# Expert tiles: square root and reciprocal in place of a power, the cast moved, 39 tiles

### What does this kernel compute?

```python
def _moe(x, Wg, W1, b1, W2, b2):
    xf = x.reshape(S * B, D)
    idx = jnp.argmax(xf @ Wg.T, axis=-1)
    out = jnp.zeros_like(xf)
    for e in range(E):                      # E = 8 experts, D = 128, DF = 512
        m = (idx == e)[:, None].astype(xf.dtype)
        h = jax.nn.relu(xf @ W1[e] + b1[e])
        out = out + m * (h @ W2[e] + b2[e])
    return out.reshape(S, B, D)
y = _layer_norm(x + _mha(x, Wqkv, bqkv, Wo, bo), g1, be1)
z = _layer_norm(y + _moe(y, Wg, W1, b1, W2, b2), g2, be2)   # (v - mu) * rsqrt(var + EPS) * g + b
...
x = _layernorm(x + _L0_ffn_ref(x, ...), axis=-1)            # (v - m) / sqrt(v + eps)
```

### Which lines change?

The power on GpSimd is replaced by a square root on ScalarE (`deviation`) and a reciprocal on DVE (`rstd`). The cast of row numbers to m_orow moves from the first norm to the second, behind m_rg. The scatter runs three pairs behind. The fortieth tile, which never holds rows, is left out: the last pair has one tile. Edits that only turn `range(2)` into `range(tiles(n))` are cut, with slices that follow from them.

```diff
+    USED = NG + E - 1
...
-        mhalf = sb("m_mhalf", [P, 4])
+        sd = sb("m_sd", [P, 4])
...
+        def tiles(n):
+
+            return min(2, USED - 2 * n)
...
-            def rstd(n):
-                pool.wait_ge(s_ve, 2 * n + 1 if n < NTP else 2 * NTP)
-                if n >= 2:
-                    pool.wait_ge(s_rb, n - 1)
-                if n >= 3:
-                    pool.wait_ge(s_fo, 2 * n - 4)
-                nc.gpsimd.tensor_tensor(rs[:, n % 2], ve[:], mhalf[:], ALU.pow).then_inc(s_rs, 1)
...
-            for n in range(NTP + 4):
+            for n in range(NTP + 3):
                 if n < NTP:
                     add_bias(n)
-                if 1 <= n <= NTP + 1:
-                    rstd(n - 1)
-                if n >= 4:
-                    scatter(n - 4)
+                if n >= 3:
+                    scatter(n - 3)
...
             def first_norm(n):
...
-                if n >= OQ:
-                    dve.wait_ge(s_out[n % LQ], 32 * (n // LQ - 1))
-                nc.vector.tensor_copy(orow[:, n % OQ], rows[:, n % RL, :, XC]).then_inc(s_ix, 1)
                 dve.wait_ge(s_ra, n + 1)
                 if n >= 1:
-                    dve.wait_ge(s_rs, n)
+                    dve.wait_ge(s_sd, n)
...
+            def rstd(n):
+                dve.wait_ge(s_sd, n + 1)
+                if n >= 3:
+                    dve.wait_ge(s_fo, 2 * n - 4)
+                used = slice(0, 4 if n >= 1 else 2)
+                nc.vector.reciprocal(rs[:, n % 2, used], sd[:, used]).then_inc(s_rs, 1)
+                dve.wait_ge(s_rs, n + 1)
...
             def second_norm(n):
...
-                dve.wait_ge(s_rs, n + 1)
+                dve.wait_ge(s_rl[n % RL], rows_loaded(n))
+                if n >= OQ:
+                    dve.wait_ge(s_out[n % LQ], 32 * (n // LQ - 1))
+                nc.vector.tensor_copy(orow[:, n % OQ, 0:tiles(n)], rows[:, n % RL, 0:tiles(n), XC]).then_inc(s_ix, 1)
+                rstd(n)
                 if n >= 1:
                     last_shift(n - 1)
...
+            def deviation(n):
+                act.wait_ge(s_ve, 2 * n + 1 if n < NTP else 2 * NTP)
+                if n >= 1:
+                    act.wait_ge(s_rs, n)
+                used = slice(0, 4 if n >= 1 else 2)
+                nc.scalar.activation(sd[:, used], ve[:, used], ACT.Sqrt).then_inc(s_sd, 1)
...
             for n in range(-2, NTP + 3):
                 if n + 2 < NTP:
                     pair_copy(n + 2)
+                if 1 <= n <= NTP + 1:
+                    deviation(n - 1)
                 if 0 <= n + 1 < NTP:
                     relu(n + 1)
                 if n >= 3:
```

More of the change, by code:

```diff
@@ L1505, in build_moe @@
         s_gate = sem("m_gate_passed")
-        s_k = sem("m_consts")
         s_rl = [sem(f"m_rows_loaded{k}") for k in range(RL)]
@@ L1519, in build_moe @@
         s_rs = sem("m_rstd")
+        s_sd = sem("m_deviation_ready")
         s_rg = sem("m_scaled")
@@ L1527, in build_moe @@
         block = ctx.enter_context(nc.Block())
+        def tiles(n):
+            return min(2, USED - 2 * n)
         def rows_loaded(n):
-            return 32 * (n // RL) + 32
+            return 32 * (n // RL) + 16 * tiles(n)
         def w1_loaded(n):
-            return 32 * (n // LQ) + 32
+            return 32 * (n // LQ) + 16 * tiles(n)
         def two_pairs(table, n, engine, limit):
@@ L1552, in load @@
                     sp.wait_ge(s_rb, n - RL + 1)
-                for k in range(2):
+                for k in range(tiles(n)):
                     sp.dma_start(rows[:, n % RL, k], ysort_d[bass.ds(rs_of[k], P), :]).then_inc(s_rl[n % RL], 16)
@@ L1570, in _ @@
         def _(pool):
-            nc.gpsimd.memset(mhalf[:], -0.5).then_inc(s_k, 1)
-            nc.gpsimd.memset(ve[:], 1.0).then_inc(s_k, 1)
-            pool.wait_ge(s_k, 2)
             def add_bias(n):
@@ L1579, in add_bias @@
                     pool.wait_ge(s_ra, n - 1)
-                nc.gpsimd.tensor_tensor(yb[:, n % 2], rows[:, n % RL, :, 0:DM], w1s[:, n % LQ, :, B2:B2 + DM],
+                nc.gpsimd.tensor_tensor(yb[:, n % 2, 0:tiles(n)], rows[:, n % RL, 0:tiles(n), 0:DM],
+                                        w1s[:, n % LQ, 0:tiles(n), B2:B2 + DM],
                                         ALU.add).then_inc(s_yb, 1)
-            def rstd(n):
-                pool.wait_ge(s_ve, 2 * n + 1 if n < NTP else 2 * NTP)
-                if n >= 2:
-                    pool.wait_ge(s_rb, n - 1)
-                if n >= 3:
-                    pool.wait_ge(s_fo, 2 * n - 4)
-                nc.gpsimd.tensor_tensor(rs[:, n % 2], ve[:], mhalf[:], ALU.pow).then_inc(s_rs, 1)
             def scatter(n):
@@ L1593, in scatter @@
                 pool.wait_ge(s_ix, n + 1)
-                pool.wait_ge(s_fo, 2 * n + 2)
+                pool.wait_ge(s_fo, 2 * n + tiles(n))
                 if n >= LQ:
@@ L1602, in scatter @@
                         oob_is_err=False).then_inc(s_out[n % LQ], 16)
-            for n in range(NTP + 4):
+            for n in range(NTP + 3):
                 if n < NTP:
                     add_bias(n)
-                if 1 <= n <= NTP + 1:
-                    rstd(n - 1)
-                if n >= 4:
-                    scatter(n - 4)
+                if n >= 3:
+                    scatter(n - 3)
             for q in range(LQ):
-                pool.wait_ge(s_out[q], 32 * len(range(q, NTP, LQ)))
+                pool.wait_ge(s_out[q], sum(16 * tiles(n) for n in range(q, NTP, LQ)))
         @block.vector
         def _(dve):
-            dve.wait_ge(s_k, 2)
             def stats(n, src, st, s_st, mv, s_mv, ve_of):
-                for t in range(2):
+                for t in range(tiles(n)):
                     nc.vector.bn_stats(st[:, t], src[:, t]).then_inc(s_st, 1)
-                dve.wait_ge(s_st, 2 * n + 2)
+                dve.wait_ge(s_st, 2 * n + tiles(n))
                 dve.sem_inc(s_gate, 1)
-                for t in range(2):
+                for t in range(tiles(n)):
                     nc.vector.bn_aggr(mv[:, t], st[:, t]).then_inc(s_mv, 1)
-                dve.wait_ge(s_mv, 2 * n + 2)
-                nc.vector.tensor_scalar(ve_of, mv[:, :, 1], EPS, None, ALU.add).then_inc(s_ve, 1)
+                dve.wait_ge(s_mv, 2 * n + tiles(n))
+                nc.vector.tensor_scalar(ve_of, mv[:, 0:tiles(n), 1], EPS, None, ALU.add).then_inc(s_ve, 1)
             def first_norm(n):
@@ L1631, in first_norm @@
                 dve.wait_ge(s_yb, n + 1)
-                nc.vector.tensor_tensor(ra[:], pO[n % 2][:, 0:2 * DM].rearrange("p (k d) -> p k d", k=2), yb[:, n % 2],
-                                        ALU.add).then_inc(s_ra, 1)
-                if n >= OQ:
-                    dve.wait_ge(s_out[n % LQ], 32 * (n // LQ - 1))
-                nc.vector.tensor_copy(orow[:, n % OQ], rows[:, n % RL, :, XC]).then_inc(s_ix, 1)
+                nc.vector.tensor_tensor(ra[:, 0:tiles(n)],
+                                        pO[n % 2][:, 0:tiles(n) * DM].rearrange("p (k d) -> p k d", k=tiles(n)),
+                                        yb[:, n % 2, 0:tiles(n)], ALU.add).then_inc(s_ra, 1)
                 dve.wait_ge(s_ra, n + 1)
                 if n >= 1:
-                    dve.wait_ge(s_rs, n)
-                stats(n, ra, sta, s_sta, mva, s_mva, ve[:, 0:2])
+                    dve.wait_ge(s_sd, n)
+                stats(n, ra, sta, s_sta, mva, s_mva, ve[:, 0:tiles(n)])
+            def rstd(n):
[5 more added lines that the diff above has]
+                dve.wait_ge(s_rs, n + 1)
             def last_shift(n):
@@ L1648, in second_norm @@
             def second_norm(n):
-                for t in range(2):
+                for t in range(tiles(n)):
                     nc.vector.scalar_tensor_tensor(rg[:, t], ra[:, t], mva[:, t, 0:1], g2b[:], ALU.subtract,
                                                    ALU.mult).then_inc(s_rg, 1)
-                dve.wait_ge(s_rs, n + 1)
+                dve.wait_ge(s_rl[n % RL], rows_loaded(n))
[3 more added lines that the diff above has]
+                rstd(n)
                 if n >= 1:
                     last_shift(n - 1)
-                dve.wait_ge(s_rg, 2 * n + 2)
+                dve.wait_ge(s_rg, 2 * n + tiles(n))
                 if n >= 2:
@@ L1665, in second_norm @@
                     dve.wait_ge(s_sh, n)
-                stats(n, rb[:, n % 2], stb, s_stb, mvb, s_mvb, ve[:, 2:4])
+                stats(n, rb[:, n % 2], stb, s_stb, mvb, s_mvb, ve[:, 2:2 + tiles(n)])
             for n in range(NTP):
@@ L1670, in _ @@
                 second_norm(n)
-            dve.wait_ge(s_rs, NTP + 1)
+            rstd(NTP)
             last_shift(NTP - 1)
@@ L1680, in pair_copy @@
                     act.wait_ge(s_h, 2 * n - 2)
-                nc.scalar.copy(yT[:, n % 2].rearrange("p k t -> p (k t)"), pT[n % 2][:, 0:2 * P]).then_inc(s_yc, 1)
```

(7 more changed lines are left out.)

### What did one profiled run look like?

One profiled execution on the slowest core, in us unless ns is written; L12 is line 12 of the kernel. 1 busy time (PEld: TensorE's weight loads), 2 busy tenths in 40 slices (PEclk: granted clock), 3 DMA queues, 4 the chain that ended last, 5 costly groups with the idle time before them and its releaser, 6 DMA issues. The chain is left out here.

```text
span 891.8 us, 12166 instructions
## 1 busy us (share of the span) xinstructions
PE 651.6 (73%) x2817; PEld 393.5 (44%) x2817; DVE 700.3 (79%) x1370; ACT 423.7 (48%) x832; POOL 634.6 (71%) x446
## 2 busy tenths in 40 slices
PE   3577796896986886868958666478888883399860
PEld 1332343333334323325423233267777772398760
DVE  4599999999989999999999993157777766077772
ACT  1757465573583573664655432143343320267751
POOL 3769799798797896996997993414555556047785
PEclk9888798997998999988989988599888865599985
DMA  6424444453343444442443500221112401567620
GB/s 167 167 96 145 141 141 145 125 170 144 108 155 128 153 144 134 129 168 101 153 144 123 170 26 15 54 62 49 60 63 72 130 25 66 195 215 235 202 98 19
DMA packets 60324, 107.90 MB, mean 121 GB/s; under 512 B 12824, under 2 KB 34662, under 8 KB 60274
## 3 DMA queue, kind: packets, MB, share of 16 engines
q1 hardware_dynamic: 56882, 100.43, 34.8%
q0 software_dynamic: 2816, 6.37, 2.0%
q10 hardware_dynamic: 576, 0.53, 0.2%
HBM read 83.00 MB, written 11.63 MB: 106 GB/s over the span
## 5 line engine op out<-in xcount | busy, mean ns | idle before, releaser
L348 POOL TENSOR_TENSOR hc<-hb,cR 128x1024 f32<-128x1024 f32 x128 | 299.9, 2353 | 58.6 <-DVE hb L620 55.7
L735 PE MATMUL pY<-hc,ident 128*128 128x512 f32 x512 | 259.3, 647 | 49.4 <-POOL hc L348 45.4
L456 ACT ACTIVATE pA<-delta,aneg 128x512 f32 (+1 forms) x256 | 173.8, 690 | 166.5 <-DVE hb L620 155.1
L735 PEld LDWEIGHTS pY<-hc,ident 128*128 128x128 f32 x512 | 100.9, 205 | 200.6 <-issue 117.8
L620 DVE TENSOR_TENSOR_SCAN hb<-pA,bt 128x512 f32<-128x512 f32 x144 | 167.2, 1202 | 0.4
L620 DVE TENSOR_TENSOR_SCAN hb<-pA,btp 128x512 f32<-128x512 f32 x112 | 135.5, 1210 | 10.4 <-ACT pA L456 9.0
L341 POOL TENSOR_TENSOR btp<-dtu,bR 128x1024 f32<-128x1024 f32 x56 | 131.9, 2355 | 5.7 <-ACT dtu L422 5.7
L608 DVE TENSOR_TENSOR bt<-pU,bR 128x1024 f32<-128x1024 f32 x72 | 86.2, 1198 | 1.2 <-ACT dtu L422 1.2
L694 PE MATMUL pre<-xnT,wtap 128*128 (+1 forms) x128 | 65.4, 661 | 3.2 <-DVE delta L574 2.1
L1087 POOL TENSOR_TENSOR a_rs<-a_ve,a_mhalf 128x2 f32<-128x2 f32 x16 | 11.5, 720 | 70.4 <-DVE a_ve L1290 70.4
L1689 ACT ACTIVATE m_hT<-m_pH,m_w1s 128x128 f32<-128x128 f32 x160 | 43.6, 382 | 10.6 <-PE m_pH L1728 10.1
(11 more groups left out here) (198 smaller groups left out, 1128.2 us busy)
## 6 DMA issues: line engine op xcount, KB each, us to landing
bR<-bc_rows SPq DMA_DIRECT2D x64, 512.0 KB, 4.7
cR<-bc_rows SPq DMA_DIRECT2D x64, 512.0 KB, 3.9
m_w1s<-w1x SPq DMA_DIRECT2D x40, 322.0 KB, 3.0
m_rows<-ysort SPq DMA_DIRECT2D x40, 130.0 KB, 2.7
x_grouped<-x SPq DMA_DIRECT2D x64, 32.0 KB, 1.9
a_xg<-x_grouped SPq DMA_DIRECT2D x16, 128.0 KB, 2.1
w1x<-in_L_ffn_W SPq DMA_DIRECT2D x8, 256.0 KB, 3.3
w<-in_L_ffn_W SPq DMA_DIRECT2D x8, 256.0 KB, 3.7
```

The costliest lines, as they stand in the source:

```text
L348: nc.gpsimd.tensor_tensor(hc[:, n % HCB], hb[:, n % 4], cR[:, n // 2 % RQ, n % 2].unsqueeze(1).to_broadcast([P, H, L]), ALU.mult).then_inc ...
L456: nc.scalar.activation(pA[:, h], at(delta, i, off=h * L), ACT.Exp, scale=aneg[:, h, n:n + 1]).then_inc(s_a, 1)
L735: mm = nc.tensor.matmul(pY[:, h], ident[:], hc[:, n % HCB, h], start=(n == 0), stop=False)
```

### How fast was the old version?

| what | value |
|---|---|
| median of 3 runs | 889.98 us (887.47 to 891.51) |
| the profiled execution | 893.57 us, span 891.8 us |
| busy over the span: PE, DVE, ACT, POOL | 73%, 79%, 48%, 71% |
| one pair of expert tiles, from one m_rb to the next (832.47 to 837.26 us) | 4.79 us |
| first m_ra and last scatter of the expert tiles, starts | 780.89 and 885.93 us |

### Did it help?

The kernel now needs 2.2% more time.

The change makes the kernel slower: 909.77 us (909.32 to 910.06, 4 runs) against 890.67 us (887.47 to 891.51, 4 runs), a ratio of 1.0221 with a 95% interval of 1.0194 to 1.0248.

| | before | after |
|---|---|---|
| span of the profiled execution | 891.8 | 907.5 |
| first m_ra starts | 780.89 | 776.39 |
| last scatter ends | 886.90 | 902.62 |
| the stage, between these two | 106.0 | 126.2 |
| m_rb of pair 1 to m_rb of pair 17 (16 periods) | 77.5 (4.85 each) | 104.7 (6.54 each) |

A forecast was written before the change was run, and what follows sets the result against it. The prediction took the expert tiles to bound the kernel, through a loop of DVE, square root, relus and finals: 890 + 28 (loop) + 1 (table load) - 8 (end) = 911 us, 902 to 920 in 8 of 10 cases.

The forecast's parts named there:

- The loop: Expert tiles: m_rb waits for final(n-2) behind square root and relus; period 6.54 us against 4.79, +28 us over some 16 pairs.
- The end: Last pairs and scatters: backlog of at most one tile behind the last final, and one tile less; 8 us off.
- The table load: ScalarE: one more table load adds up to 1.3 us, entered in the sum as 1.
- TensorE's clock: Expert tiles: TensorE has slack at 6.5 us a pair; a lower clock in its gaps could raise the time, unsized.
- The other side: Expert tiles: ScalarE early enough that m_rb doesn't wait; period near 4.4 us, about 875 us; any faster result given 0.06.

### Why was the prediction right?

**The main cause.** Moving the reciprocal square root from GpSimd to ScalarE put the square root of pair n ahead of the relus of pair n+2 and of the last step of pair n-2 in ScalarE's program. VectorE can write m_rb of pair n only when that last step has read the buffer. So two finals and eight relus, which had been done well ahead, came into the loop of every pair. VectorE idled 32.0 us for it, and the period went from 4.85 to 6.54 us. Moving only the finals ahead of the square root brought the kernel from 909.8 to 877.0 us. A third buffer of m_rb, with ScalarE's order left alone, brought it to 885.2. Adding to the kernel before only a wait of ScalarE for the same input at the same place, with no square root in it, took that from 891.8 to 930.6. The cause is shown from both sides.

**The loop.** The prediction gave 6.54 us a pair: 3.13 on VectorE, 0.2 for the square root, 2.18 relus, 0.88 finals, 0.15 hand-overs. A pair whose loop nothing disturbed measured 6.37: 3.19, 0.14 until the relus start, 2.15, 0.76 and 0.13. The mean of 16 pairs was 6.54, as forecast, and that is luck: the sum of the loop was about 0.2 us too long, and a term that it lacked made it up. In six of the 16 pairs GpSimd's add lay upon the m_ve that the square root waits for, and m_ve took 0.42 to 0.78 us in place of 0.17, 2.7 us more in all. Three pairs (from 782.89, 815.37 and 842.08 us) hold a further stop of VectorE of 0.36 us that the profile doesn't explain, and the last pair of the 16 is about 1 us shorter, with four relus only. One of the six, in which m_ve takes 0.77 us:

```profile
825.37 0.75 POOL L1581 TENSOR_TENSOR m_yb<-m_rows,m_w1s 128x256 f32<-128x256 f32 x1
825.38 0.77 DVE L1617 TENSOR_SCALAR m_ve<-m_mva 128x2 f32<-128x2 f32 x1
```

The step gave 28 us for some 16 pairs, counted from a quiet pair of 4.79 us before; against the mean of 4.85 measured were 27.2.

**The end.** The prediction took 8 us off for the last pairs and the end, with a backlog of at most one tile behind the last final. That step failed in part: three scatters still started behind the last final, because the finals of the last three pairs, five tiles, came within 3.6 us (894.82 to 898.40), and scatters start 1.28 us apart. From the last m_rb to the end the kernel gained 4.2 us, and the last two periods, which no longer have relus in the loop, gave 1.1: 5.3 in place of 8. The start of the stage, for which the sum had no gain, gave 1.7 (from the first m_ra to the second pair's m_rb 8.2 us before, 6.5 after). So the stage grew by 27.2 - 5.3 - 1.7 = 20.2 us where 28 + 1 - 8 = 21 was forecast; that the total came so close is in part luck.

**The table load.** The change needs one more load of ScalarE's function table, for the square root, which was put at up to 1.3 us. It takes 1.28 us but starts while VectorE is at its first statistics, and the first square root comes about 0.3 us later than it would without it (0.36 us behind m_ve, where later ones follow in 0.03):

```profile
777.00 1.28 ACT L1688 ACT_TABLE_LOAD   x1
777.48 0.25 DVE L1615 BATCH_NORM_AGGREGATE m_mva<-m_sta 128x2 f32<-128x6 f32 x2
777.76 0.17 DVE L1617 TENSOR_SCALAR m_ve<-m_mva 128x2 f32<-128x2 f32 x1
...
778.29 0.20 ACT L1688 ACTIVATE m_sd<-m_ve 128x2 f32<-128x2 f32 x1
```

The stage has one such load, though 21 square roots stand among 156 relus and 39 identities. The Trainium skill, "ScalarE: Activation LUTs", section "Table sets: the hidden batching unit", says that cheap functions such as relu, copy and identity are in every set, and the trace agrees. The Trainium skill, "ScalarE: Activation LUTs", section "What ACT_TABLE_LOAD costs", adds a drain of about 1.38 us to each switch to a different set; here the square root starts 0.01 us behind the load and the load 0.02 us behind the copy ahead of it, so no such drain is seen in this place, and the measurement decides.

**TensorE's clock.** The prediction named a lower clock as a further risk. The granted clock did fall, between full-speed stretches, as busy time (first the engine's in us, then the clock behind PE, PEld, DVE, ACT and POOL) by stretches of the kernel after shows:

```profile
825.00:835.00 10.00, 5.04 (x42) 4.86 (x43) 5.92 (x26) 5.73 (x22) 3.82 (x5) 1.00 0.41 141
...
855.00:865.00 10.00, 9.99 (x65) 9.63 (x64) 6.42 (x28) 3.96 (x15) 4.14 (x5) 0.75 0.40 136
```

From 855 to 865 us the mean granted clock was 0.75: it was 0.50, that is 1.2 GHz, from 854 to 860 us, after TensorE had stood idle for 3.02 us until the relus of the pair came. TensorE was busy throughout the stretch, and still no wait of VectorE for m_pO, nor of ScalarE for m_pH, appears between 790 and 890 us. The pair from 855.56 us, in this stretch, took 6.97 us, and so did the pair from 822.37 us at a clock of 1.00; in both m_ve took 0.77. The clock was not on the path.

**The other side.** Had ScalarE kept ahead, the prediction said, VectorE's own work would set a period near 4.4 us and about 875 us in all. The kernel with the finals moved ahead of the square root measured 4.38 us and 877.0. The exchange of the power for a square root and a reciprocal is thus no loss by itself. Whether it is a gain is not settled: with the power back on GpSimd and the rest of the change kept, the kernel took 882.7 us, and the intervals of the two ratios (0.982 to 0.990 and 0.983 to 0.995) overlap.

### What carries over to other kernels?

When work moves to an engine that is far from busy, look at the place it takes in that engine's program order, not at its duration: everything behind it now waits for its input. Follow each buffer that the waiting engine must get back; if the step that frees it stands behind the new instruction, the whole of that engine's work in between enters the loop. Issuing the step that frees the buffer first, or adding one more buffer, then pays: here the one gave back 33 us and the other 25, while the exchange of instructions itself showed no clear gain.

### What did the runs show of the hardware?

Small VectorE operations took longer when GpSimd worked beside them, up to nearly five times as long. Two m_rb operations (inputs of 128x128 from SBUF) took 0.61 us alone. In the kernel with a third buffer, GpSimd's add of 0.75 us started 0.02 us ahead of them: the first took 0.88 us, and the two 1.15. In the kernel with only a wait added they took 1.56 us: the first, 0.82, started 0.40 us behind the start of a scatter's issue and ended 0.25 us behind its end; the second, 0.81, started 0.18 us behind the start of the add and ended 0.15 us behind its end. A 128x2 m_ve with a single tensor input went from 0.17 to 0.77 us beside the same add (in the changed kernel), and a 128x2 m_shift from 0.16 to 0.77 us beside a scatter's issue of 0.99 us (with a third buffer). Where the add falls follows from the rhythm of the whole loop, and that may be why two kernels with the same operations, one with the finals moved and one with a third buffer, differed by 0.5 us a pair (4.38 and 4.88); no run here shows it. The Trainium skill, "SBUF — State Buffer", section "Who interferes with whom", says that a VectorE instruction with two SBUF inputs contends with a GpSimd instruction that reads SBUF. The rows of m_rb agree: in both kernels the operation that started just behind the add took 0.81 to 0.88 us and ended 0.15 us behind it.
